# Routing of the last tiles ahead of the last matrix, reordered expert tables, six row buffers

**Profiler page.** The page is one execution under the profiler, slowest core; times in us unless marked ns, Lnnn a source line. Parts: engine busy times, 40 slices in busy tenths (PEclk is TensorE's granted clock), DMA queues, the critical chain, the costliest instruction groups (busy, mean ns, idle before and its releaser), DMA issues.

```text
span 420.4 us, 8132 instructions
## 1 busy us (share of the span) xinstructions
PE 383.6 (91%) x2273; PEld 331.5 (79%) x2273; DVE 310.5 (74%) x737; ACT 178.5 (42%) x312; POOL 277.3 (66%) x303
## 2 busy tenths in 40 slices
PE   1899989999999999999999696799899999999980
PEld 1788869879889889899788475688788888888870
DVE  4686887977779889698896994577576766676754
ACT  1375584463653553554453362453233223333310
POOL 3743949977386596596597650896986740577771
PEclk9899999999999999999999998899999999999996
DMA  6871569878879789688769956547764722233245
GB/s 209 304 276 51 170 222 326 268 202 269 263 222 301 242 245 322 219 258 268 216 215 339 372 171 209 209 140 245 276 248 150 274 87 74 88 92 90 69 128 177
DMA packets 54485, 89.43 MB, mean 213 GB/s; under 512 B 4658, under 2 KB 34810, under 8 KB 53420
## 3 DMA queue, kind: packets, MB, share of 16 engines
q1 hardware_dynamic: 43044, 75.33, 53.6%
q10 hardware_dynamic: 8776, 8.03, 5.9%
q0 software_dynamic: 2624, 5.56, 4.5%
HBM read 56.13 MB, written 32.77 MB: 211 GB/s over the span
## 4 chain that ended last, share of the span: by engine, by line
PE 64%; DVE 12%; DMA 9%; issue 7%; POOL 4%; POOLq 1%; ACT 1%; DVEq 1%; ACTq 0%
PE ps L997 25%; PE ps L1306 19%; PE ps L1201 6%; DMA xblk<-expert_rows 3%; DVE acc L1418 3%; PE ps L1203 3%; PE ps L1149 2%; PE ps L1340 2%; DMA expert_out<-ysum 2%; PE ps L1282 1%; DMA picked<-expert_out,ypos_i 1%; PE ps L1051 1%; DMA expert_rows<-xn_all,posi_all 1%; POOL picked L723 1%; POOLq L720 1%
## 5 line engine op out<-in xcount | busy, mean ns | idle before, releaser
L592 POOL TENSOR_TENSOR lo<-raw,hi 128x512 fp32r<-128x512 f32 x62 | 80.9, 1333 | 53.1 <-DVE acc L1418 48.7
L1306 PE MATMUL ps<-weights,bT_hi 128*128 x232 | 73.2, 397 | 0.0
L997 PE MATMUL ps<-hi,w1T_lo 128*128 128x512 f32 x128 | 53.1, 414 | 1.1 <-DVE w1T_lo L1359 1.0
L1306 PE MATMUL ps<-weights,bT_lo 128*128 x116 | 49.2, 425 | 2.1 <-DVE bT_lo L1359 2.1
L997 PE MATMUL ps<-hi,w1T_hi 128*128 128x512 f32 x128 | 50.7, 396 | 0.0
L1306 PEld LDWEIGHTS ps<-weights,bT_hi 128*128 128x128 f32 x232 | 44.5, 192 | 7.8
L997 PE MATMUL ps<-lo,w1T_hi 128*128 128x512 f32 x128 | 50.4, 394 | 0.0
L1201 PE MATMUL ps<-v,pT_hi 128*128 128x256 f32 (+3 forms) x242 | 44.8, 286 | 0.7 <-DVE pT_lo L1359 0.7
L1754 DVE TENSOR_TENSOR ps<-ps,bias 128x512 f32<-128x512 f32 x29 | 20.3, 699 | 32.6 <-PE ps L1306 25.2
L1418 DVE SCALAR_TENSOR_TENSOR acc<-raw,b1T,acc 128x512 f32<-128x512 f32 x48 | 42.0, 874 | 1.4
L1306 PE MATMUL ps<-weights,gT_hi 128*128 x232 | 42.7, 282 | 0.0
(11 more groups left out here) (226 smaller groups left out, 969.2 us busy)
## 6 DMA issues: line engine op xcount, KB each, us to landing
expert_rows<-zeros SPq DMA_DIRECT2D x11, 1024.0 KB, 10.4
raw<-in_L_ffn_wg SPq DMA_DIRECT2D x8, 1024.0 KB, 6.5
raw<-in_L_ffn_wv SPq DMA_DIRECT2D x8, 1024.0 KB, 7.4
products<-ring SPq DMA_DIRECT2D x28, 256.0 KB, 5.6
landed<-products SPq DMA_DIRECT2D x7, 1024.0 KB, 7.6
adj_sb<-in_adj SPq DMA_DIRECT2D x10, 677.0 KB
bias<-biases SPq DMA_DIRECT2D x8, 640.0 KB, 5.2
w1raw<-in_L_ffn_w SPq DMA_DIRECT2D x8, 512.0 KB, 5.3
```

The source lines that it names most:

```text
L592: G.tensor_tensor(lo[j % RAWS][:, k, :], raw[j % RAWS][:, k, :], r32(hi[j % HIS][:, k, :]), ALU.subtract).then_inc(m_lo, 1)
L997: last = nc.tensor.matmul(o, a, b, start=begins and n == 0, stop=ends and n == len(m) - 1)
L1306: last = nc.tensor.matmul(o, stationary[i][:, k, :], part(e, ats[j] + k * width, width), start=n == 0, stop=n == len(m) - 1)
```

**Starting point.**

| what | before |
|---|---|
| device time, median of 3 runs | 423.33 us |
| profiled execution, span | 420.4 us |
| TensorE matmul busy | 383.6 us (91%) |
| VectorE busy | 310.5 us (74%) |
| ScalarE busy | 178.5 us (42%) |
| GpSimd busy | 277.3 us (66%) |
| L997 matmuls hi with w1T_hi, 128x512, x128 | mean 396 ns |
| HBM traffic over the span | 211 GB/s |

**Task.**

```python
x = x + attention(layernorm(x), adj, adj)      # softmax(q k^T / 16 + adj + adj) v
xf = layernorm(x)                              # (1354, 256)
probs = softmax(xf @ router_w + router_b)      # (1354, 8)
topk_p, topk_i = top_k(probs, 2)
gates = zeros((1354, 8)).at[arange(1354)[:, None], topk_i].set(topk_p)
h = einsum('td,edh->teh', xf, w1) + b1         # 8 experts, hidden 512
gated = silu(einsum('teh,ehf->tef', h, wg) + bg) * (einsum('teh,ehf->tef', h, wv) + bv)
y = einsum('tef,efd->ted', gated, w2) + b2
out = x + einsum('ted,te->td', y, gates)
```

**Change tried.** The last tiles are routed and placed ahead of VectorE's accumulation for the last matrix, whose four rests now all lie on VectorE (two were GpSimd's). The last tile is scattered with all 128 rows, its 54 spare rows going to rows at the end of the first two regions that hold no node; the row tensor gets 128 rows in front. The tables take fewer instructions and wait only for what they read; the gate weights are made within the first block step. There are six row buffers in place of four: SyncE loads five of them ahead, and ScalarE loads the sixth-next block's rows at the start of a step. The first row transposes stand one group of matmuls before the end of the last matrix product. Each engine reads the expert number of a block once, after that block's predecessor has been started.

```diff
-    ROWS, YSUMS = 4, 3
+    ROWS, YSUMS = 6, 3
...
-        def experts_of(engine, s):
-            return nc.values_load_multi_w_load_instructions(
-                step_experts[0:1, s + 2, :], engines=[engine], min_val=0, max_val=E - 1)[1]
...
+            store_product(2 * TILES + 7)
             sp.wait_ge(scattered, 16 * TOPK * TILES)
-            sp.dma_start(xblk[:, 0, :], xs[0:P, :]).then_inc(rows_in[0], 16)
-            store_product(2 * TILES + 7)
+            sp.dma_start(xblk[:, 0, :], xs[P:2 * P, :]).then_inc(rows_in[0], 16)
             sp.wait_ge(rows_done, 1)
-            for i in range(1, 3):
-                row = sp.value_load(at(block_row[0:1, :], i), min_val=0, max_val=E * REGION - P)
+            for i in range(1, ROWS):
+                row = sp.value_load(at(block_row[0:1, :], i), min_val=P, max_val=E * REGION)
                 sp.dma_start(xblk[:, i, :], xs[bass.ds(row, P), :]).then_inc(rows_in[i], 16)
...
+            G.iota(posi_all[:, TILES - 1, :], pattern=[[REGION, TOPK]], base=P + TILES * P, channel_multiplier=1
+                   ).then_inc(consts, 1)
+            G.memset(xn2_all[:, TILES - 1, :], 0.0).then_inc(consts, 1)
...
+            G.memset(thresholds[:, :, 0:1], -1.0).then_inc(consts, 1)
...
             def scatter(t):
-                n = width(t)
                 pool.wait_ge(rows_cleared, 16 * (t + 1))
                 pool.wait_ge(posi_done, t + 1)
                 for k in range(TOPK):
                     pool.indirect_dma_start(
-                        out=xs, out_offset=bass.IndirectOffsetOnAxis(ap=posi_all[:n, t, k:k + 1], axis=0),
-                        in_=xn2_all[:n, t, :], in_offset=None).then_inc(scattered, 16)
+                        out=xs, out_offset=bass.IndirectOffsetOnAxis(ap=posi_all[:, t, k:k + 1], axis=0),
+                        in_=xn2_all[:, t, :], in_offset=None).then_inc(scattered, 16)
...
-            pool.wait_ge(m_hi, MATS)
-            pool.wait_ge(acc_done, KH * (MATS - 1) + 2)
-            for k in range(2):
-                chunk_lo(MATS - 1, k)
             scatter(TILES - 3)
             count_tile(TILES - 2)
             scatter(TILES - 2)
...
             matrix_hi(MATS - 1)
+            keep_bias_row(LATE, MIX)
             xn2T_part(TILES - 1)
-            keep_bias_row(LATE, MIX)
             w1_hi(LATE // 2 + 1, LATE % 2, COMB)
             keep_product(2 * LATE)
-            sum_hi(MATS - 1)
             keep_product(2 * LATE + 1)
             down_hi(0)
             keep_bias_row(LATE + 1, MIX)
             slot_hi(1)
+            sum_hi(MATS - 1)
             keep_product(2 * LATE + 2)
             down_hi(1)
             keep_product(2 * LATE + 3)
-            act.wait_ge(gate_in, 1)
-            nc.scalar.activation(gate_e[:, :, :], gate_e[:, :, :], ACT.Exp).then_inc(gate_exp, 1)
 
             def load_rows(b):
-                if b >= ROWS:
-                    act.wait_ge(bT_mm, b - ROWS + 1)
-                row = act.value_load(at(block_row[0:1, :], b), min_val=0, max_val=E * REGION - P)
+                act.wait_ge(bT_mm, b - ROWS + 1)
+                row = act.value_load(at(block_row[0:1, :], b), min_val=P, max_val=E * REGION)
...
+            act.wait_ge(gate_step, 1)
+            nc.scalar.activation(gate_e[:, :, :], gate_e[:, :, :], ACT.Exp).then_inc(gate_step, 1)
 
             act.wait_ge(ys_cleared, 16 * CLEARS)
+            act.wait_ge(rows_done, 1)
             act.wait_ge(scattered, 16 * TOPK * TILES)
 
             def experts(s):
+                if s + ROWS < BLOCKS:
+                    load_rows(s + ROWS)
...
-                if s + 3 < BLOCKS:
-                    load_rows(s + 3)
...
             turn_w1(LATE // 2 + 1, LATE % 2, COMB)
             rank(TILES - 3)
             route(TILES - 2)
+            multiply(LATE, 0, range(KH // 2))
             turn_xn2(TILES - 1)
-            multiply(LATE, 0, range(KH // 2))
+            multiply(LATE, 0, range(KH // 2, KH))
             route(TILES - 1)
-            multiply(LATE, 0, range(KH // 2, KH))
             rank(TILES - 2)
             multiply(LATE, 1, range(KH - 1))
             rank(TILES - 1)
...
+            pe.wait_ge(prod_done, 2 * LATE + 2)
+            multiply(LATE + 2, 1, range(KH - 1))
             turn_rows(0)
-            pe.wait_ge(prod_done, 2 * LATE + 2)
-            multiply(LATE + 2, 1)
+            multiply(LATE + 2, 1, range(KH - 1, KH))
...
+            expert = {0: 0}
+
+            def load_expert(s):
+                if s == 1:
+                    pe.wait_ge(experts_set, 1)
+                if 0 < s < BLOCKS:
+                    expert[s] = pe.value_load(at(block_expert[0:1, :], s), min_val=0, max_val=E - 1)
+
             def experts(s):
-                e_y, e_gu = experts_of(mybir.EngineType.PE, s)
+                e_y, e_gu = expert.get(s - 2), expert.get(s)
...
+                    load_expert(s + 1)
...
             place_rest(TILES - 4)
-            gather_bias(MATS - 1, range(KH // 2))
             choose(TILES - 2)
             place_tile(TILES - 3)
             w1_rest(LATE // 2 + 1, LATE % 2, COMB)
-            gather_bias(MATS - 1, (2,))
             choose(TILES - 1)
             V.tensor_tensor(late_hot[:, :, :], hot_all[:, :, 0, E - 2:E], hot_all[:, :, 1, E - 2:E], ALU.add
                             ).then_inc(chosen_done, 1)
             place_tile(TILES - 2)
-            gather_bias(MATS - 1, (3,))
             place_tile(TILES - 1)
-            dve.wait_ge(m_lo, KH * (MATS - 1) + 2)
-            last_rest((2, 3))
+            gather_bias(MATS - 1)
+            dve.wait_ge(m_hi, MATS)
+            dve.wait_ge(m_lo, KH * (MATS - 1))
+            last_rest()
...
+            n_over = table(V.tensor_tensor(over[:, :, :], tokens.rearrange("p (e a) -> p e a", a=1)
+                                           .broadcast_to([P, E, TILES]), thresholds[:, :, :], ALU.is_gt))
+            n_most = table(V.tensor_reduce(gate_s[:, 0, :], scores_all[:, :, :], AX_X, ALU.max))
+            after(n_over)
+            n_nblk = table(V.tensor_reduce(nblk, over[:, :, :], AX_X, ALU.add))
...
+            n_row = table(V.tensor_reduce(row, p1, AX_X, ALU.add))
+            after(n_expert)
+            V.tensor_copy(block_expert[:, :], e_of).then_inc(experts_set, 1)
...
+            n_beyond = table(V.tensor_tensor(beyond[:, :, :],
+                                             row_count.rearrange("p k (t a) -> p (k t) a", a=1)
+                                             .broadcast_to([P, TOPK * TILES, TILES]),
+                                             thresholds[:, 0:1, :].broadcast_to([P, TOPK * TILES, TILES]), ALU.is_gt))
+            after(n_beyond)
+            n_blocks = table(V.tensor_reduce(block_count.rearrange("p k t -> p (k t)"), beyond[:, :, :], AX_X, ALU.add))
...
             def gate_weights():
-                dve.wait_ge(gate_exp, 1)
-                table(V.tensor_reduce(gate_s[:, 1, :], gate_e[:, :, :], AX_X, ALU.add))
-                table(V.reciprocal(gate_s[:, 2, :], gate_s[:, 1, :]))
-                table(V.tensor_tensor(gate_e[:, :, :], gate_e[:, :, :], over_experts(gate_s[:, 2, :]), ALU.mult))
-                for k in range(TOPK):
-                    table(V.tensor_tensor(gate_h[:, :, :], gate_e[:, :, :], hot_all[:, :, k, :], ALU.mult))
-                    table(V.tensor_reduce(gates[:, k, :], gate_h[:, :, :], AX_X, ALU.add))
-
-            gate_weights()
-            dve.sem_inc(tables_done)
+                dve.wait_ge(gate_step, 2)
+                chosen_e = hot_delta[:, :, :].rearrange("p (t k) e -> p t k e", k=TOPK)
+                n_sum = table(V.tensor_reduce(gate_s[:, 1, :], gate_e[:, :, :], AX_X, ALU.add))
+                n_chosen = table(V.tensor_tensor(chosen_e, gate_e[:, :, :].rearrange("p t (a e) -> p t a e", a=1)
+                                                 .broadcast_to([P, TILES, TOPK, E]), hot_all[:, :, :, :], ALU.mult))
+                after(n_sum)
+                n_inv = table(V.reciprocal(gate_s[:, 2, :], gate_s[:, 1, :]))
+                after(n_chosen)
+                n_raw = table(V.tensor_reduce(at_row, hot_delta[:, :, :], AX_X, ALU.add))
+                after(n_raw)
+                last = table(V.tensor_tensor(gates[:, :, :], at_row.rearrange("p (t k) -> p k t", k=TOPK),
+                                             gate_s[:, 2:3, :].broadcast_to([P, TOPK, TILES]), ALU.mult))
+                after(last)
+                dve.sem_inc(tables_done)
...
+                if s == 0:
+                    gate_weights()
```

More of the change, by code:

```diff
@@ L167, in attention_then_top2_experts @@
         block_row = keep.place("block_row", [P, 32], I32)
-        step_experts = keep.place("step_experts", [P, BLOCKS + 4, 2], I32)
+        block_expert = keep.place("block_expert", [P, BLOCKS], I32)
+        until = keep.place("until", [P, TOPK, TILES, TILES])
         thresholds = keep.place("thresholds", [P, E, TILES])
@@ L185, in attention_then_top2_experts @@
```

(118 more changed lines are left out.)

15 lines of the change are left out of this document (5 added, 10 removed).

**Estimate beforehand.** TensorE was taken to bound the kernel, with waits to win at the turn to the experts. 8.2 + 2.8 + 1.7 = 12.7 us, less 3.2 us given back, net 9.5 us: 423.3 to 413.8 us, range 409.5 to 419.5 us.

**After the run.** The kernel now needs 2.8% less time.

| what | before | after |
|---|---|---|
| device time, median of 4 runs each | 423.11 us | 410.55 us |
| lowest to highest | 421.19 to 426.29 us | 408.95 to 411.86 us |
| ratio | | 0.972, 95% interval 0.968 to 0.977 |
| profiled execution, span | 420.4 us | 410.1 us (411.86 us by its own time) |
| TensorE / VectorE / GpSimd busy | 383.6 / 310.5 / 277.3 us | 382.5 / 304.6 / 275.2 us |

The change takes off 12.6 us, 2.8%. TensorE is busy for nearly as long as before (1.1 us less in a span that is 10.3 us shorter): what went away is mostly waiting, and a stretch of slower matmuls that the next rows show.

A forecast was written before the change was run, and what follows sets the result against it.

The forecast's parts named there:

- 12.7 us won: At the turn to the experts and in later row waits: 8.2 us waits, 2.8 us slow matmuls, 1.7 us later row waits.
- 3.2 us kept back: Given back because the last matrix's rests all stand on VectorE and the second block's rows wait for a table: 3.2 us.
- The place of the gain: At the turn to the experts, TensorE waits of 8.2 us were to be won.
- The routing path: Last tile's routing, scatters, row load: VectorE's 3.32 us one-hot pair and accumulations between routing steps move behind the routing.
- The last scatter: Begun at 248.46 us before the change, ahead of the first rows; should come about 6 us earlier.
- slow matmuls: Six matmuls after each of two late waits, 0.63 us against 0.396 us on average: estimated 2.8 us more to win.
- the later row waits: In the block pipeline, later rows are on chip before they are asked for, taking away 1.7 us of TensorE's waits.
- the 2.1 us wait for the rests: TensorE's wait for the rest of the second block's rows, 2.1 us, counted in the 8.2 us.
- The way to the other side: GpSimd's late weight splits hold up blocks three and four, VectorE's rests the last product: 424 us; over 1% slower 0.03.

**Why the prediction was right, and where its sum was not.**

The main cause of the 12.6 us: rows are asked for earlier in the block pipeline, and routing and scatters end earlier ahead of it. With the row loads put back alone the kernel took 418.2 us against 410.6 us; with the routing order put back alone, 415.3 us. Made to the kernel before by themselves, the two brought 5.4 and 2.8 us, and together 9.0 us of the 12.6 us (each known to 2 to 4 us). The other 3.5 us belong to what is left of the change: the first row transposes behind three quarters of the last product, the tables, the reads.

- **The forecast** was 413.8 us in a range of 409.5 to 419.5 us, faster with a chance of 0.86. Measured were 410.55 us. The gain was 9.5 us by the sum (12.7 us won, 3.2 us kept back) and 12.6 us measured, 3.1 us more.
- **The place of the gain**, the turn from the matrix products to the experts, held in large part. Measured from one and the same transpose of w1, the third block's row transposes came 12.0 us earlier after the change (33.5 us after it, not 45.5), and the last block's 13.2 us earlier.
- **The routing path** was read rightly. The prediction said that VectorE's 3.32 us one-hot pair and the accumulations between the routing steps stretched it. Without GpSimd's two chunks of that matrix beside it the pair takes 0.36 us; with the old routing order put back, 3.31 us, while GpSimd worked on them for 2.51 us. The last scatter was forecast about 6 us earlier and came 4.8 us earlier from the same transpose on. The Trainium skill, "SBUF — State Buffer", section "SBUF: two separate sides", says that VectorE in some modes and GpSimd take a shared port pair as an exclusive lock for a whole instruction; by that rule, the trace agrees in the main: 3.31 us beside the chunks, 0.36 us without, and the long one ended 0.04 us after the second chunk (240.04 against 240.00 us). It lasted through two GpSimd instructions, though, and its recorded start stands 0.6 us ahead of the first. The scatters that GpSimd issues are not the cause: in all seven profiled kernels without the chunks the pair began beside a scatter and took at most 0.4 us.
- **The waits and slow matmuls by the two traces.** From 226 to 400 us TensorE waited 11.4 us before and 2.1 us after the change (waits for the last blocks' sums left out), 9.3 us less; the sum had 9.9 us for them. The 11.4 us hold a wait of 1.3 us ahead of the transposes of the last tile's rows, which the sum left out. For slow matmuls the prediction estimated 2.8 us: in the kernel before the granted clock was 0.50 from 255.7 to 259.1 us and from 265.9 to 269.3 us, in the kernel after 1.00 over that whole part; half of these 6.8 us, 3.4 us, is the most that it cost (an estimate). Together 12.7 us: the sum before anything was kept back.
- **The term that made the sum short: 3.2 us kept back** for the last matrix's rests on VectorE and the second block's rows waiting for a table. After the change TensorE's waits are 0.5 and 0.2 us at the ranking, where it waited 3.0 us before, and 1.4 us in four small ones in the pipeline, 0.4 us at most each; the trace puts none down to a rest of the last matrix.
- **The step that failed: the later row waits were taken as 1.7 us** (5.0 less 3.3), the idle time that stood in the trace. As a difference between the two traces that is near: from the third block to the last it took 128.1 us before and 126.9 us after. As the worth of early row loads it is far too small: they brought 5.4 us when made alone, and 7.6 us came back when they alone were undone. The idle time leaves out what a wait does to the blocks behind it. In the kernel before, the blocks that should take 4.86 us took 6.30 us at the tenth and 5.43 us at the seventeenth, and summed over all of them from the tenth on, the stretch was 2.5 us, not 1.7. In the pipeline started earlier, rows that land 7.68 us after their request became the limit: without early loads the wait grew from 1.3 to 3.55 us, two blocks took 8.6 and 6.5 us, and the clock granted over the next 10 us was 0.83. So the new early start with the old row loads gives back much of what the start won; the routing order made alone indeed had its third block 4.6 us ahead and its last only 1.1 us. In the times themselves this interaction is small (9.0 us for both, 8.2 us as the sum); in the one trace of each, from the transpose of w1 to the end, it is 9.2 us against 5.8. Of the 5.4 us some 2 us fell at the turn, by the trace: the wait ahead of the second block was 1.1 us, not 2.1, and the granted clock behind it stayed full, where in the kernel before it was 0.50 up to 269.3 us. Why that wait was shorter is not settled.
- **A term that was counted in full and was worth less when put back:** the 2.1 us wait for the rests (what rounding leaves) of the second block's rows, with 1.4 us of slow matmuls behind it. With the tables put back in their old order and place, a wait of 2.49 us came back ahead of the second block, but the slow matmuls did not: the granted clock stayed 1.00. That kernel took 410.9 us, 0.3 us more than the full change, and by its trace 1 to 2 us more. With the old reading of expert numbers it took 410.95 us. Either alone costs nothing that the times can show; whether both together would was not tried. This term was too large and that of the row loads too small, so that the terms added up to the measured gain is in part luck: undone singly they are not worth what the sum gives them.
- **Six buffers** are not what did it. With four buffers, and loads still at the head of a step, the kernel took 410.8 us and waited 0.3 us for rows. What counts is that a load is requested two blocks further ahead in time, and ahead of the step's waits, not behind the result store: the tenth block's load left 16.1 us before its use with four buffers so, and 4.2 us before TensorE was ready for it with the loads behind the store. The Trainium skill, "DMA: Bandwidth & Descriptors", section "Issuing engines are not separate DMA queues", says that DMAs issued by different engines run on the same 16 DMA engines and interleave; by that rule, the trace agrees: ScalarE's 128 KB row load took 7.68 us while SyncE's loads of 0.5 to 1 MB ran (DMA share 0.91), and in the kernel before 6.24 us in such a stretch, 1.91 us where the DMA share was 0.33, and 2.1 us in the median.
- **The way to the other side**, GpSimd's weight splits coming late: the first began at 258.10 us, 3.9 us earlier than before, and no wait of TensorE for one stands in the trace. The slower outcome of 424 us did not come.

Open: how the last 3.5 us divide between the place of the first row transposes and the tables with the reads; by the ratios they are only 1.8 us, by the traces from the transpose of w1 on 3.5 us. The traces point to the former: with the new routing and row loads alone, a wait of 2.2 us for the first rows is left, and behind it

```profile
253.70:257.10 3.40, 3.40 (x10) 2.63 (x9) 3.09 (x11) 0.00 (x0) 0.00 (x0) 0.50 0.45 133
```

so that the second block's row transposes came 3.7 us later than after the whole change, and the third's 5.1 us. But the place of the transposes was not run by itself.

**What to carry to other kernels.**

In a software pipeline ask of every load how long it takes when the big loads run, not at its median, and request it that far ahead; the depth of the buffer matters only if the request comes early enough to use it, and a request placed behind a wait for a store loses its lead. A wait's idle time is not its price: 1.7 us of row waits stood in the trace and asking for the rows early was worth 5.4 us. Measure how much the steps around a wait are stretched, and ask what the wait becomes once the stage starts earlier. Time a small wait by putting it back: one of 2.5 us here cost 0.3 us by the medians, and no more than 1 to 2 us by the trace. And look at what follows a wait in each case: some of the waits here were followed by matmuls at half the granted clock, others were not.

**What the runs showed of the hardware.**

- The first 25 us of the kernel go one of two ways, and the change does not choose which. The first matmul on `acc_lo` began at 47.1 to 47.5 us in seven of the ten profiled executions and at 49.1 to 49.2 us in the other three: the kernel after, the same with the routing put back, and the kernel before with the routing alone. The kernel after with four row buffers, or with the old reads, starts with the same instructions and was among the seven. In the kernel before, 258-column matmuls took 0.42 us up to 19.7 us, at a granted clock of 0.51 (16.7 to 20.1 us), and 0.28 us from 20.3 us on, at 0.99; in the kernel after they still took 0.42 us at 21.8 us. It moves a single span by 2 us, as much as several of the parts under test, so stretches were compared from a later common event. What decides it is open.
- One VectorE pair on 128x8 elements took 3.3 us in three kernels with GpSimd's chunks beside it, and 0.4 us or less in the seven without: nine times as long for two of the smallest instructions, on the path of everything behind. In all three it was the first of the two that took 3.18 us, and it ended within 0.04 us of the second chunk.
- A wait of TensorE of 2 us or more is not always followed by the lower clock. In the kernel before, 3.27 us of waiting stood ahead of 255.88 us and the granted clock was 0.50 from 255.7 us; with the tables put back, the clock stayed 1.00 behind a wait of 2.49 us.
